# Masks of pairs 0 and 1 by GpSimd's selects, keys laid out 1 to 3 rows later, the first half's PV visits together

## What was changed

The four rows of keys around each query row were ordered with the core's own class first; now core c reads the sequence's rows 3-c later, so that key row r of a block is position r-(3-c). The mask on a diagonal block then depends on the places in the block alone and is the same for all cores. The first 3-c rows of block 0 hold no key: their values and their ones are multiplied by a table `valid` of 0 and 1. Pairs 0 and 1 no longer get L953's mask product; eight `affine_select` of GpSimd put zeros into the probabilities in their place, between its pieces 11, 13 and 15. All four PV visits of the first half come behind pair 2's last score step and wait for all eight selects. In pairs 1 to 3 the second max unit takes its mask by a product instead of within VectorE's reduction. ScalarE's part of `gu10` moves behind pair 2's last exponential.

```diff
 BIG = 3.0e38
-CAPPED = 2
+SELECTED, CAPPED = (0, 1), 2
 PIECE = 256
...
 SCALE = 1.0 / np.sqrt(HD)
-T_COSK, T_SINK, T_COSQ, T_SINQ, T_MASK, T_CAP, T_EYE, T_END = np.cumsum([0, TB * HD, TB * HD, HD, HD, P, P, P]).tolist()
+T_COSK, T_SINK, T_COSQ, T_SINQ, T_MASK, T_CAP, T_VALID, T_EYE, T_END = np.cumsum([0, TB * HD, TB * HD, HD, HD, P, P, HD, P]).tolist()
 
...
 PU = 6
-PE_MASKED = [u for u in range(NPAIR * PU) if u % PU >= (2 if u >= PU else 4)]
+PE_MASKED = [u for u in range(NPAIR * PU) if u % PU >= (1 if u >= PU else 4)]
 PARTS = ((0,), (1,), (2, 3))
...
         ATTENTION += [("T", j + 1)] * (i == T_AFTER)
-        ATTENTION += [("V", 0, 0), ("V", 0, 1)] * (j == 2 and i == 2) + [("V", 0, 2), ("V", 0, 3)] * (j == 2 and i == 5)
+        ATTENTION += [("V", 0, kb) for kb in range(TB)] * (j == 2 and i == SU - 1)
 ATTENTION += [("S", 3, i) for i in range(SU)] + [("V", 1, 0), ("V", 1, 1), ("O", 0), ("V", 1, 2), ("V", 1, 3)]
...
 PAUSES = (6, 9, 12)
+SELECTS = {11: [(0, 0), (0, 1), (0, 2), (0, 3)], 13: [(1, 0), (1, 1)], 15: [(1, 2), (1, 3)]}
 WD_ALONG = ("wd1", "wd2")
...
 
-BETWEEN = {(2, 2): "gu10", (3, 5): "gu11"}
+BETWEEN = {(2, 5): "gu10", (3, 5): "gu11"}
 SCALAR = [("T", 0), ("H", "gu03")]
...
             pool.memset(q3[:, :, MROW:LAST].bitcast(F32), 0.0).then_inc(pads_ready, 1)
-            pool.memset(vone[:, :, :, HD:2 * HD], 1.0).then_inc(pads_ready, 1)
+            pool.memset(vone[:, 1:TB, :, HD:2 * HD], 1.0).then_inc(pads_ready, 1)
             for j in range(2):
...
             pool.tensor_copy(maskb, tab[:, T_MASK:T_CAP]).then_inc(masks_ready, 1)
+            pool.tensor_copy(vone[:, 0, :, HD:2 * HD], tab[:, T_VALID:T_EYE].unsqueeze(1).broadcast_to([P, NKV, HD])).then_inc(valid_ready, 1)
 
...
             pool.wait_ge(masks_ready, 3)
+            pool.wait_ge(valid_ready, 1)
             for n, (rows, value) in enumerate(((slice(MROW, MROW + MROWS), 1.0), (slice(MROW, MROW + 2), 0.0))):
...
             pool.wait_ge(pads_ready, 8)
+            pool.wait_ge(first_rstd, 1)
+            pool.tensor_tensor(v_scale[:, :], rstd[:, 0:1], tab[:, T_VALID:T_VALID + 1], ALU.mult).then_inc(valid_ready, 1)
             for i in range(2):
...
                     "p t (h d) -> p t h d", d=HD), k3[:, 2 * i:2 * i + 2, :, 0:HD], ALU.subtract).then_inc(k_stacked, 1)
+
+            def select_probs(j, kb):
+
+                half, pair = divmod(j, 2)
+                pool.wait_ge(exp_done, j * SU + 2 * min(kb, 2) + 2)
+                p = probs_of(half, kb)[:, 2 * pair:2 * pair + 2, 0:P].rearrange("p e (h q) -> p e h q", q=QB)
+                pool.affine_select(p, p, [[0, 2], [0, G], [SHARE, QB]], ALU.is_ge, 0.0, base=SHARE - 1,
+                                   channel_multiplier=-1).then_inc(probs_masked, 1)
+
             for n, name in enumerate(GU_EARLY):
...
                     ins = pool.tensor_tensor(lo[:, cols], raw[:, cols], hi[:, cols], ALU.subtract)
-                ins.then_inc(w_lo[name], 1)
+                    if o == raw.shape[1] - PIECE:
+                        ins.then_inc(w_lo[name], 1)
+                    for j, kb in SELECTS.get(done, ()):
+                        select_probs(j, kb)
 
...
             act.wait_ge(first_rstd, 1)
+            act.wait_ge(valid_ready, 2)
             for t in range(TB):
+                factor = rstd[:, t:t + 1] if t else v_scale[:, :]
                 act.activation(vone[:, t, :, 0:HD], ps[:, V_BANK, t * P:(t + 1) * P].rearrange("p (g d) -> p g d", d=HD),
-                               ACT.Copy, scale=rstd[:, t:t + 1]).then_inc(v_copied, 1)
+                               ACT.Copy, scale=factor).then_inc(v_copied, 1)
             copy_qT(3)
...
                 p = probs_of(half, kb)[:, 2 * pair:2 * pair + 2, 0:P]
-                dve.tensor_tensor(p, p, tab[:, T_CAP:T_EYE].unsqueeze(1).broadcast_to([P, 2, P]),
+                dve.tensor_tensor(p, p, tab[:, T_CAP:T_VALID].unsqueeze(1).broadcast_to([P, 2, P]),
                                   ALU.min).then_inc(probs_capped, 1)
...
 
-                project(q_psum, ps[:, Q_BANK[i], 0:D // 2], lambda k: xT[:, k, 0:S:SHARE], wq, WIDE[i])
+                project(q_psum, ps[:, Q_BANK[i], 0:D // 2], lambda k: xT[:, k, SHARE - 1:S:SHARE], wq, WIDE[i])
             k_transposes(1)
...
                     ins = pe.matmul(dst, kT[:, j, e, kb * P:(kb + 1) * P], src, start=(kb < TB - 1),
-                                    stop=(j == CAPPED and kb == PARTS[part][-1]), skip_group_check=True)
-                if j == CAPPED:
+                                    stop=(j in (*SELECTED, CAPPED) and kb == PARTS[part][-1]), skip_group_check=True)
+                if j in (*SELECTED, CAPPED):
                     ins.then_inc(score_psum, 1)
...
 
-                if j == CAPPED:
+                if j in (*SELECTED, CAPPED):
                     return
...
 
-                pe.wait_ge(exp_done, (2 * half + 1) * SU + 2 * min(kb, 2) + 2)
-                if half == CAPPED // 2:
-                    pe.wait_ge(probs_capped, kb + 1)
-                if kb == 0:
-
-                    pe.wait_ge(*((pv_copied, 1) if half else (v_copied, TB)))
+                if (half, kb) == (0, 0):
+                    pe.wait_ge(probs_masked, TB * len(SELECTED))
+                    pe.wait_ge(v_copied, TB)
+                if (half, kb) == (1, 0):
+                    pe.wait_ge(exp_done, 3 * SU + 4)
+                    pe.wait_ge(probs_capped, 2)
+                    pe.wait_ge(pv_copied, 1)
+                if (half, kb) == (1, 2):
+                    pe.wait_ge(exp_done, NPAIR * SU)
+                    pe.wait_ge(probs_capped, TB)
                 for i in range(HALF):
...
 
-def classes(c):
-
-    return [c] + [i for i in range(SHARE) if i != c]
+def positions(c):
+
+    return np.maximum(np.arange(S) - (SHARE - 1 - c), 0)
 
...
 
-    inside = (SHARE * np.arange(QB)[:, None] + np.array(classes(c))[None, :]).ravel()
-    cosk, sink = rope_tables(np.arange(TB)[:, None].repeat(P, 1).ravel() * P + np.tile(inside, TB))
+    cosk, sink = rope_tables(positions(c))
     cosk, sink = [a.reshape(TB, P, HD).transpose(1, 0, 2).reshape(P, TB * HD) for a in (cosk, sink)]
...
     cosq, sinq = rope_tables((np.arange(TB)[:, None] * P + own[None, :]).ravel())
-    mask = np.where(np.tile(own, G)[:, None] >= inside[None, :], 0.0, NEG)
+    mask = np.where(SHARE * np.tile(np.arange(QB), G)[:, None] + SHARE - 1 >= np.arange(P)[None, :], 0.0, NEG)
     cap = np.where(mask.T == 0.0, BIG, 0.0)
-    return np.concatenate([cosk, sink, cosq, sinq, mask, cap, np.eye(P)], axis=1).astype(np.float32)
+    valid = np.where(np.arange(P) >= SHARE - 1 - c, 1.0, 0.0)[:, None].repeat(HD, 1)
+    return np.concatenate([cosk, sink, cosq, sinq, mask, cap, valid, np.eye(P)], axis=1).astype(np.float32)
 
...
         b, c = core // SHARE, core % SHARE
-        rows = xs[b][:, :, classes(c)].reshape(TB, P, D)
+        rows = xs[b].reshape(S, D)[positions(c)].reshape(TB, P, D)
         first = np.concatenate([rows[:2], by_k(wk).reshape(1, P, D), rows[2:]])
```

More of the change, by code:

```diff
@@ L206, in layer_kernel @@
         gate_scale, _ = place("gate_scale", [P, 1], F32)
+        v_scale, _ = place("v_scale", [P, 1], F32)
         minus_mean, _ = place("minus_mean", [P, 1], F32)
@@ L227, in layer_kernel @@
         k_psum, q_psum, v_psum, v_copied = sem("k_psum"), sem("q_psum"), sem("v_psum"), sem("v_copied")
-        first_rstd = sem("first_rstd")
+        first_rstd, valid_ready = sem("first_rstd"), sem("valid_ready")
         rope_done, hi_stacked = sem("rope_done"), sem("hi_stacked")
@@ L236, in layer_kernel @@
         pv_psum, pv_copied, pvt_psum = sem("pv_psum"), sem("pv_copied"), sem("pvt_psum")
-        probs_capped, o_ready = sem("probs_capped"), sem("o_ready")
+        probs_masked, probs_capped, o_ready = sem("probs_masked"), sem("probs_capped"), sem("o_ready")
         ot_psum, ot_copied = sem("ot_psum"), [sem(f"ot_copied{i}") for i in range(2)]
```

## The program it belongs to

```python
# x: [2, 512, 512]; 32 query heads, 8 key/value heads of 16, G = 4
x = x + layernorm(attention(layernorm(x)))      # causal, with rotary positions
x = x + layernorm(ffn(layernorm(x)))            # 512 -> 1376 -> 512
# attention:
scores = einsum('bkgqd,bkvd->bkgqv', q, k) * (1 / sqrt(16))
scores = where(causal, scores, finfo(float32).min)
probs = softmax(scores)
out = einsum('bkgqv,bkvd->bkgqd', probs, v)
return out.reshape(b, 512, 512) @ Wo.T
# ffn (inputs / 128): trunc(clip(silu(gate) * up * 128, -128, 127)) as int8, then down, rounded in the same way
```

## Baseline

| what | before |
|---|---|
| median of 3 runs | 87.15 us (87.15 to 87.48) |
| the profiled execution's own time | 87.0 us |
| its span on the slowest core, by the trace | 84.8 us |
| TensorE (PE) busy | 73.3 us, 86% |
| VectorE (DVE) busy | 69.8 us, 82% |
| ScalarE (ACT) busy | 52.5 us, 62% |
| GpSimd (POOL) busy | 35.6 us, 42% |
| chain that ended last: PE, DVE, DMA, ACT | 62%, 18%, 6%, 6% |
| mask products L953 | 18, of which 12 in pairs 0 and 1 |

### Profiler output for the unedited kernel

One profiled execution on the slowest core, in us unless ns is written; L12 is line 12 of the kernel. 1 busy time (PEld: TensorE's weight loads), 2 busy tenths in 40 slices (PEclk: granted clock), 3 DMA queues, 4 the chain that ended last, 5 costly groups with the idle time before them and its releaser, 6 DMA issues.

```text
span 84.8 us, 1383 instructions; the slowest of 8 cores (83.9 to 84.8 us)
## 1 busy us (share of the span) xinstructions
PE 73.3 (86%) x482; PEld 55.5 (65%) x482; DVE 69.8 (82%) x164; ACT 52.5 (62%) x91; POOL 35.6 (42%) x48
## 2 busy tenths in 40 slices
PE   3981989999879999999998979999999999999300
PEld 1340979999679657675555457746888889999200
DVE  4656892979989899898999885799999979972990
ACT  6023653319999999999889458945991329208130
POOL 7960169420875448193596591000896000000000
PEclk9999999999999999999999999999999999999995
DMA  0989989999999999999700000000000000000003
GB/s 16 241 112 334 339 302 335 332 348 336 336 321 313 348 359 351 345 344 326 276 11 0 0 0 8 0 0 0 0 0 0 0 0 0 0 8 0 0 0 124
DMA packets 2742, 13.08 MB, mean 154 GB/s; under 512 B 304, under 2 KB 816, under 8 KB 1712
## 3 DMA queue, kind: packets, MB, share of 16 engines
q1 hardware_dynamic: 2592, 12.86, 47.4%
q10 hardware_dynamic: 144, 0.13, 0.4%
HBM read 12.73 MB, written 0.26 MB: 153 GB/s over the span
## 4 chain that ended last, share of the span: by engine, by line
PE 62%; DVE 18%; DMA 6%; ACT 6%; issue 3%; SPq 1%; DVEq 0%
PE ps L1059 18%; PE ps L816 7%; DMA x<-first 6%; PE ps L943 6%; PE ps L909 5%; PE ps L1075 5%; PE ps L967 5%; PE ps L989 4%; PE ps L811 3%; PE ps L859 3%; ACT probs L490 2%; PE ps L1018 2%; DVE kT L618 2%; DVE rope_sum L602 2%; PE ps L977 1%
## 5 line engine op out<-in xcount | busy, mean ns | idle before, releaser
L377 POOL TENSOR_TENSOR gul<-gu_raw,guh 128x256 fp32r<-128x256 f32 x24 | 19.9, 858 | 13.9 <-ACT guh L423 8.7
L490 ACT ACTIVATE probs<-ps 128x384 f32<-128x384 f32 (+1 forms) x24 | 11.5, 533 | 0.9 <-PE ps L943 0.2
L943 PE MATMUL ps<-qT,kT 128*128 128x256 f32 (+2 forms) x32 | 10.3, 385 | 0.0
L909 PE MATMUL ps<-kT,qT 128*128 128x512 f32 (+2 forms) x24 | 8.7, 387 | 0.8 <-ACT qT L437 0.7
L386 POOL TENSOR_TENSOR wdl<-wd_raw,wdh 128x256 fp32r<-128x256 f32 x4 | 5.4, 1371 | 8.4 <-DVE gate_scale L743 8.4
L859 PE MATMUL ps<-warm 128*128 128x512 bf16 x23 | 7.0, 451 | 1.3 <-POOL warm L338 1.3
L647 DVE TENSOR_REDUCE mx<-ps 128x1 f32<-128x384 f32 (+2 forms) x14 | 7.3, 553 | 0.7 <-PE ps L921 0.7
L1059 PE MATMUL ps<-gul,x2h 128*128 128x512 f32 (+1 forms) x24 | 6.9, 368 | 0.0
L394 ACT ACTIVATE sd<-mv,epsc 128x1 f32<-128x1 f32 x8 | 2.2, 291 | 7.2 <-DVE mv L564 7.2
L653 DVE CUSTOM_DVE_ANT_0 ps<-ps,mask_wide 128x512 f32<-128x512 f32 (+1 forms) x10 | 6.4, 690 | 0.2 <-PE ps L909 0.2
L423 ACT ACTIVATE guh<-gu_raw 128x1024 fp32r<-128x1024 f32 x6 | 6.4, 1070 | 0.0
(11 more groups left out here) (127 smaller groups left out, 189.5 us busy)
## 6 DMA issues: line engine op xcount, KB each, us to landing
gu_raw<-gu SPq DMA_DIRECT2D x4, 1024.0 KB, 15.8
wd_raw<-wd SPq DMA_DIRECT2D x1, 2816.0 KB, 16.3
gu_raw<-gu SPq DMA_DIRECT2D x1, 1408.0 KB, 25.7
x<-first SPq DMA_DIRECT2D x4, 256.0 KB, 5.6
wq<-wq SPq DMA_DIRECT2D x1, 1024.0 KB, 9.1
wo_raw<-wo SPq DMA_DIRECT2D x1, 1024.0 KB, 22.8
wk<-first SPq DMA_DIRECT2D x1, 256.0 KB, 5.6
own<-own SPq DMA_DIRECT2D x1, 256.0 KB, 9.7
```

Source lines behind the costliest of these rows:

```text
L377: ins = pool.tensor_tensor(lo[:, cols], raw[:, cols], hi[:, cols], ALU.subtract)
L490: act.activation(probs[half][:, 2 * pair + e, o:end], ps[:, S_BANK[n % len(S_BANK)], 0:end - o], ACT.Exp, scale=float(SCALE)).then_inc(exp ...
L909: ins = pe.matmul(blocks(max_bank(u), n * len(heads)).rearrange("p (e k) q -> p e k q", k=n), qT[:, j, qb * P:(qb + 1) * P], kT[:, j, head ...
L943: ins = pe.matmul(dst, kT[:, j, e, kb * P:(kb + 1) * P], src, start=(kb < TB - 1), stop=(j == CAPPED and kb == PARTS[part][-1]), skip_grou ...
```

## A guess before measuring

It took attention pairs 0 to 2 as TensorE-bound, VectorE close behind. TensorE's 0.85 us saving would leave 0.4 at pair 3's scores; late selects might cost 0.2, leaving 0.2 to 0.3: 86.9 us, range 86.3 to 88.6.

## On the chip

About level: a run takes 0.5% more time than it did.

The changed kernel takes 87.55 us (median of 22 runs, 87.06 to 89.05) against 87.1 us of the kernel before on the same chip. The ratio is 1.005, with a 95% interval of 1.0033 to 1.0068: slower by half a per cent, some 0.4 us. Slower executions, over 1.5% above the fastest of the same kernel or with one die clearly behind at a lower granted clock, count in no ratio of this document.

The account below looks back on a forecast made before the run.

Parts of the forecast that it names:

- TensorE gains 0.85 us: Attention stage: twelve mask products out of pairs 0 and 1 save 1.04 us, added ones in pairs 1-3 cost 0.2.
- VectorE ends the maxima 0.6 to 0.8 us earlier: Pairs 1 to 3: plain reductions replace masked ones, perhaps 0.1 us less each, and VectorE loses its short waits.
- TensorE waits about 0.4 us for VectorE; 0.4 us of gain is left at pair 3's scores.: Before pair 3's max transposes: PV visits no longer fill TensorE, so it waits 0.4 us; 0.4 us gain remains.
- the order I wrote down for GpSimd: From 34.0 us: four selects, two pieces, two selects, two pieces, two selects, ending near 40.4.
- The selects: 0.45 us each, the last at 40.4, TensorE at the visits at 40.2.: First-half PV visits: eight GpSimd selects take 3.6 us in all; ending after TensorE arrives may cost 0.2 us.
- the strongest way to the other side: Selects take 0.8 us or more, last ends near 43.2, PV and pair 3 wait 3 us; slower overall: chance 0.32.
- From there the tail follows unchanged.: After pair 3's scores start: exponentials, copy of PV and tail stay as before, if the selects are in time.

Follow-up runs that it names:

- the kernel with both edits: Changed kernel with pair 1's selects together, GpSimd's piece 14 held until pair 3's split, and PV visits in two places again; no ratio, 87.69 to 94.68 us.

## Looking back

### Why the prediction was wrong

I had forecast a gain of 0.2 to 0.3 us; the kernel became slower by 0.5% (0.33 to 0.68%), 87.55 against 87.1 us.

**The main cause.** Before TensorE can transpose a pair's row maxima, VectorE splits them in two parts, by a cast and a subtraction of 128x8. The selects pushed two of GpSimd's weight pieces (subtractions of 128x256) into the moment in which it splits those of pair 3. There the cast, beside the second piece, took 0.69 us and the subtraction, beside a select, 0.34, in place of 0.17 each, on all eight cores, and the split ended 11.62 us after pair 0's split had begun instead of 10.93. TensorE had nothing else to do, because the PV visits (probabilities by values) had been moved from this point, and waited 0.97 us. With GpSimd held until the split was over and nothing else of weight changed (pair 1's last two selects moved forward), pair 3's scores came at 14.30 us in place of 14.98, and the ratio to the kernel before was 1.0012 (0.998 to 1.0045) in place of 1.005 (1.0033 to 1.0068); the intervals overlap, so it is the traces that show it. The sum at pair 3's scores, by the traces: moving the visits and ScalarE's part of the weights `gu10` alone costs 0.28 us, the rest of the change without the hold-up gives back 0.55, the hold-up costs 0.68; together 0.41, which is what the changed kernel lost there. At the first gate product the loss was 0.51 us, and without the hold-up 0.19 us of it was still there. So the hold-up accounts for 0.32, and freeing the split would not by itself have brought the gain that I forecast; the rest lies in the tail, below.

**The Trainium skill on this.** SBUF — State Buffer, "Who interferes with whom", says that a cast of VectorE that can use both port pairs, and an operation with two inputs in SBUF, contend with GpSimd for a shared pair, which the one that issues first keeps for its whole instruction, and that a reduction never contends on this chip. The trace agrees: the cast began 0.07 us after the second piece did and ended within 0.02 us of it, and the subtraction, which has both its inputs in SBUF, ended with the select beside it; the five reductions ahead of them took 2.54 us with GpSimd busy throughout, and 2.55 in pair 1 of the same execution, where GpSimd stood idle for the last third.

**"TensorE gains 0.85 us" on mask products, "VectorE ends the maxima 0.6 to 0.8 us earlier".** Right in kind, a little too much: the split of pair 3 began 0.55 us earlier after that of pair 0 (10.56 against 11.11). Another 0.2 us went to a smaller hold-up that I had not counted either: pair 2's split, beside two selects, took 0.20 and 0.34 us in place of 0.17 each, and much the same in every kernel with selects. TensorE's own gain never showed in the changed kernel, since VectorE set the pace; with the visits back in their old place pair 3's scores came 0.70 us earlier than before (13.87 against 14.57).

**"TensorE waits about 0.4 us for VectorE; 0.4 us of gain is left at pair 3's scores."** This is the step that failed: TensorE waited 0.97 us, and pair 3's scores came 0.41 us later, not 0.4 earlier. With the split freed the wait was 0.28 us and 0.27 us of gain was there. The step took the split at its old 0.37 us, though the order I wrote down for GpSimd, with the last two pieces ahead of the last two selects, put those pieces right over it. I had looked at GpSimd only for when it would be done, and not for what it would do to VectorE meanwhile. The kernel before showed the hint: GpSimd pauses at pieces 6, 9 and 12 until the three splits before are over, and its piece 15 ended at 38.90, 0.6 us ahead of the fourth split.

**The selects: 0.45 us each, the last at 40.4, TensorE at the visits at 40.2.** Measured 0.45 us each (mean; 0.42 from one to the next), the last over at 40.15, TensorE there at 40.84. The price of the selects was right, and the strongest way to the other side (a select of 0.8 us, 89.7 us in all) did not happen. That they were in time by 0.7 us was luck, as TensorE had been held up by just that: after pair 0's split the last select ended at 12.02 us, and with the split freed TensorE came to the visits at 12.01. The time came out on the slow side in another way.

**"From there the tail follows unchanged."** Nearly: from the second half's first visit to the first gate product it took 12.03 to 12.29 us, against 12.0 before, the more the later VectorE's first cast of the down weights (`wd0`) began (2.8 to 1.2 us ahead of that visit), which waits for their load. In the kernel before a cast only 1.0 us ahead of the visit had cost nothing on one core, as VectorE's two operations behind it that cap pair 2's probabilities took 0.75 us, not 1.29: GpSimd had ended its pieces of `gu10` by then, which after the change came later from ScalarE. And it would not have held for a gain either: with the split freed, 0.69 us gained over the changed kernel at the scores left 0.32 at the first gate product. VectorE's `wd0` work stands ahead of the reciprocal that the output needs: a cast, which waits for the load, the two caps, and the low part. With the split freed the low part began 0.4 us later than before even on a core that did not wait for the load, as the caps, beside GpSimd's pieces, took 1.82 us in place of 1.28. With the low part, 1.75 us, left out the gain over the kernel before with the same left out went through, 0.25 of 0.27 us: that VectorE came late by it is shown. How much of its lateness is the load's and how much GpSimd's is not; no run parted them. In time the kernel without it took 0.9954 (0.9926 to 0.9982) of the kernel before, against 0.997 (0.9937 to 1.0003) of that control, which does not tell the two apart.

What stays open besides: a version with the visits apart, `gu10` in its old place and GpSimd's pieces spread was not tried, so how much of the 0.70 us at pair 3's scores can reach the end is not known. The masks by GpSimd, the key layout and the additional max mask were measured only together.

### What to carry to other kernels

When work is given to an idle engine, ask not only when it will be done but what its other work is pushed onto: here 3.4 us of selects were in time, and the pieces that they displaced held up a cast of 128x8. A small operation that everything waits for deserves a window in which the engine that shares its ports is quiet, and a filler on the waiting engine (here the PV visits) can do as much as the window: with the visits back TensorE's wait at this point was gone, and with GpSimd held off it fell from 0.97 to 0.28 us. And a gain reaches the end only if the work downstream was waiting for it: look for the first instruction there that waits for a load, or runs beside a busy GpSimd, and not for the work you made faster.

### What the runs showed of the hardware

- The selects of 128x256 with four-byte elements, in place, took 0.42 us from one to the next, less than a subtraction of the same size (0.70 to 0.72 us) on the same engine.
- A VectorE cast of 128x8 took 0.17 us alone and 0.69 us beside GpSimd's subtraction; a subtraction of 128x8 took 0.17 us alone and 0.34 us beside a select; a cast of 128x1024 took 0.69 us and, beside GpSimd's pieces, 1.23 us. The pieces suffered too: two took 2.05 us beside it and 1.42 without.
- With the visits in their old place TensorE waited 2.06 us for the output's reciprocal on core 5, and from 50 to 54 us of the span that core had a mean granted clock of 0.57, that is, mostly the lower of the two levels. But core 6 of the same execution waited 2.07 us and kept 1.00. In the kernel with both edits three cores waited 2.00 to 2.21 us there and had 0.63 to 0.73 in the next stretch. On five other cores of the first of these kernels the wait was 1.22 to 1.41 us, and the clock stayed at 1.00.
